# Token embedding, attention and mixture of experts on one core: VectorE's loop over the sequences starts at the attention's sums, and the score matmuls go round the four row groups

## The chip, the cores and the metric

One core of one Trainium2 chip runs the whole program. The metric is the device time of one execution in microseconds (us). Five engines work side by side, each through its own list of instructions: TensorE (PE; PEld is its weight load), VectorE (DVE), ScalarE (ACT), GpSimd (POOL) and SyncE (SP), which issues most transfers. They meet at semaphores.

## What is computed

```python
h = _L0_tok_ref(x, W, b)                      # 224x224 images, 4 shifted copies, 16x16 patches -> 196 tokens of 192
h = jnp.concatenate([h, txt], axis=1)         # + 77 text tokens: 32 sequences of 273 tokens
h = h + _L0_attn_ref(_layernorm(h), ...)      # block below
h = h + _L0_ffn_ref(_layernorm(h), ...)       # softmax router, top 2 of 8 experts, 192 -> 768 -> 192, exact gelu

# _L0_attn_ref: 12 heads of 16
latent = silu(rmsnorm(x) @ w_comp)            # 128
q, k, v = split(latent @ w_qkv)
q_f = elu(rope(rmsnorm(q))) + 1;  k_f = elu(rope(rmsnorm(k))) + 1
gate = clip(sigmoid(...latent @ w_reso...) * 1.2 - 0.1, 0.05, 0.95)
kv_states = cumsum(k_f v_f gate dt / (df + 1e-8)) * df          # along the sequence
z_states  = cumsum(k_f dt / (df + 1e-8)) * df
out = (q_f . kv_states) / clip(q_f . z_states, 1e-5)
x = x + rmsnorm(out) @ w_proj * silu(latent @ w_outgate)
return x + silu(rmsnorm(x) @ w1) * (rmsnorm(x) @ w2) @ w3
```

All of it is fp32. The running sums over the sequence are computed in three chunks of 91 tokens: inside a chunk as masked scores times values, across chunks through a state of keys times values.

## The kernel before, in words

The program is three blocks, one after another. `patches` makes the tokens from the images and writes them to memory. `sequences` takes the 32 sequences through attention and feed-forward, writes the result h to `out`, ranks the experts of every token and scatters its normed rows to their experts' places. `experts` works off tasks of 384 rows and adds to `out`. The change touches `sequences` alone.

`sequences` is a pipeline of four stages over periods. In period m, stage Front (latent, q, k, v, gate) has sequence m, Attention (scores, states, sums) has m - 1, Back (projection, feed-forward, residual) m - 2, and Tail (second norm, router, ranks) m - 3. `after` is the first norm's statistics for sequence m + 1. Each engine has a function `period(f, a, b, t, after)` in which its share of the four stages stands in an order written out by hand. The function `periods` (L485) calls it: three periods written out (`FIRST = 3`), then a loop of 14 turns with two periods in its body, then the rest written out. Two periods share a body because buffers alternate between two lanes. Every engine has its own loop, and at the end of a turn it jumps back to its body's first instruction; this jump is called a return below. 14 turns make 13 returns.

What the engines do in a period, where the change and the prediction touch it:

- VectorE (`period` from L843): `norm_in` of Tail (statistics of h2, L564 and L569), `Attention.state` (L724), the masks of score chunks 0 and 1 (`scores`, L732, four a chunk, one for each bank of `SC`), `norm_out` of Tail (L803), `project` (L758, L763), masks of chunk 2, `norm2` (L768), `top` of Tail (L809 to L823), the attention's `sums` (L740 to L742, reading what TensorE's `sums_t` wrote, L1247), `places` of Tail (L829 to L838), `head_norm` of Front (L662 onwards), the gate, the features (L705), statistics for `after` (L564 to L578), and Back's `residual` (L779, L780). The body's first instruction is that of `norm_in`, its last L780. L578 comes once a period.
- TensorE (`period` from L1316): `state` (L1210), `scores(0)` (L1223), transposes of att (L1154), `scores(1)`, `project` (L1160), `values(0)` (L1240), `scores(2)`, transposes of Tail's rows (L1154), `values(1)` (L1237, L1240), `logits` (L1300), `values(2)`, transposes for Back (L1154), then `sums_t` (L1247) with the transposes of Front's x between, `latent` (L1175), `qk` (L1181), `rest` (L1186, which waits for `att_done`, the end of VectorE's sums, since it writes into their banks), the feed-forward (`up` L1274, `down` L1281 and L1285) with the transposes of q and k (`qk_t`, L1196, which wait for VectorE's features) between.
- ScalarE copies transposed tiles out of PSUM (L992, L1004, L978), squares (L987) and applies the nonlinear functions; between L987 and VectorE's L768 stands GpSimd's root (L1086). GpSimd also issues the scatter (L1116) behind `places`.

A chunk's scores are 12 products of keys and queries, one for each head. Head 4g + r has its 16 features in the 32 partitions from 32r, so that its product uses row group r of TensorE's array, and goes to bank `SC[r]`, columns from 96g. For fp32 each product is two matmul instructions. VectorE masks one bank at a time, after `sc_mm` has told that the three products of the bank are made; for chunks 1 and 2, TensorE waits with `sc_d` until VectorE has read the bank.

## Time and profile before

| | us |
|---|---|
| median of 3 runs | 2371.04 |
| lowest, highest | 2366.2, 2375.33 |
| the profiled execution's own time | 2371.64 |
| its span, first to last instruction | 2369.8 |
| TensorE busy | 2133.8 (90%) |
| VectorE busy | 1374.4 (58%) |
| ScalarE busy | 1113.4 (47%) |
| GpSimd busy | 749.4 (32%) |
| granted TensorE clock, mean | 0.898 |

The span is one execution on the chip as the hardware profiler saw it. Busy time counts an engine's own instructions, not its waits, jumps and register operations. Matmuls overlap, so that a group's busy time is less than its count times the mean of one. The granted clock is the share of 2.4 GHz that TensorE was given; 0.50 is 1.2 GHz. An engine's idle time is named after what ended it, and "issue" stands where nothing that the profile shows did.

### The profile page before, as it was taken

Reading aid. Unit: us, or ns where it says so; the run is one execution under the profiler, and the core shown is the slowest. Engines: PE = TensorE matmul, PEld = TensorE weight load, DVE = VectorE, ACT = ScalarE, POOL = GpSimd, SP = SyncE. Lnnn points to the kernel's source line nnn. Section 1 sums busy time; section 2 is a strip of 40 time slices with the busy share of each in tenths; the row PEclk is TensorE's granted clock in tenths of the full one; section 3 lists DMA queues with packets and bytes.
Section 4 is the critical chain, followed back from the end, with each engine's and each line's share of the span. In section 5 each row is a group of like instructions: output and inputs, shape, how many; then the busy total and the mean of one; then the engine's idle time right before and its main releaser. Section 6 shows DMA issues by size and latency. Waiting matters only on the chain. (4 is left out here: it accounts for less than half of the span.)

```text
span 2369.8 us, 47088 instructions
## 1 busy us (share of the span) xinstructions
PE 2133.8 (90%) x15392; PEld 1829.5 (77%) x15392; DVE 1374.4 (58%) x4675; ACT 1113.4 (47%) x2542; POOL 749.4 (32%) x702
## 2 busy tenths in 40 slices
PE   4897699899999989999999999999479999999998
PEld 4885477777777777777777777777379999999998
DVE  4222557767676676778677676686334444444443
ACT  3553445545445454555445444454145454545442
POOL 4100013323223332334323332333224444444444
PEclk9998679989788798999888798799689999999999
DMA  9852101000000000101000000001278777777775
GB/s 230 170 125 53 27 12 30 26 22 27 20 22 27 24 22 22 29 22 32 21 21 26 23 22 23 28 22 30 66 177 184 184 183 183 184 185 185 185 186 105
DMA packets 211701, 187.41 MB, mean 79 GB/s; under 512 B 52533, under 2 KB 192793, under 8 KB 211545
## 3 DMA queue, kind: packets, MB, share of 16 engines
q1 hardware_dynamic: 179480, 157.11, 24.9%
q0 software_dynamic: 32112, 29.23, 8.1%
q14 instruction: 85, 0.69, 0.1%
q8 instruction: 24, 0.39, 0.1%
HBM read 140.31 MB, written 48.09 MB: 80 GB/s over the span
## 5 line engine op out<-in xcount | busy, mean ns | idle before, releaser
L1562 POOL DMA_INDIRECT out<-task_out,task_ids x159 | 265.0, 1667 | 392.3 <-DVE task_out L1495 335.6
L1116 POOL DMA_INDIRECT dispatched<-rows,dest x192 | 220.8, 1150 | 352.9 <-DVE rows L838 294.2
L1604 PE MATMUL psum<-task_w,task_hidden 128*128 128x192 f32 x1908 | 318.9, 326 | 0.5 <-DVE task_out L1493 0.5
L1604 PEld LDWEIGHTS psum<-task_w,task_hidden 128*128 128x128 f32 x1908 | 308.9, 190 | 0.8 <-issue 0.8
L1274 PE MATMUL psum<-back_t,w 96*128 96x273 f32 x1024 | 249.4, 396 | 0.0
L1274 PEld LDWEIGHTS psum<-back_t,w 96*128 96x128 f32 x1024 | 194.8, 191 | 49.3 <-issue 11.3
L1531 ACT ACTIVATE task_hidden<-psum,task_b 128x384 f32<-128x384 f32 x318 | 183.4, 580 | 81.7 <-PE psum L1593 80.1
L1521 ACT ACTIVATE task_w_hi<-task_w 128x768 fp32r<-128x768 f32 x106 | 83.8, 838 | 248.9 <-DMA task_b<-expert_b 248.9
L1223 PE MATMUL psum<-qk_feat_t 32*91 32x96 f32 x2304 | 168.8, 287 | 23.2 <-DVE scores L732 23.2
L1223 PEld LDWEIGHTS psum<-qk_feat_t 32*91 32x91 f32 x2304 | 151.0, 183 | 37.9 <-DVE scores L732 25.7
L992 ACT ACTIVATE back_t<-psum 96x546 f32<-96x546 f32 x64 | 39.8, 622 | 270.6 <-PE psum L1154 270.6
L732 DVE TENSOR_TENSOR scores<-psum,cst 91x273 f32<-91x273 f32 x384 | 147.8, 432 | 15.5 <-PE psum L1223 15.5
L352 PE MATMUL psum<-w_class,pixels_t 128*128 128x192 f32 (+1 forms) x840 | 140.9, 334 | 11.9 <-DVE pixels_t L255 11.8
L1493 DVE TENSOR_TENSOR task_out<-psum,task_b 128x192 f32<-128x192 f32 x159 | 56.8, 357 | 147.6 <-PE psum L1604 147.6
L1478 DVE TENSOR_TENSOR task_x_t_lo<-psum,task_x_t_hi 128x384 fp32r<-128x384 f32 x53 | 29.6, 558 | 191.3 <-ACT task_x_t_hi L1526 191.2
L352 PEld LDWEIGHTS psum<-w_class,pixels_t 128*128 128x128 f32 (+1 forms) x840 | 116.0, 163 | 25.7 <-issue 12.1
L1196 PE MATMUL psum<-cst,qk_feat 91*128 91x91 f32 x576 | 68.0, 257 | 72.3 <-DVE qk_feat L705 47.1
L1079 POOL TENSOR_TENSOR v_ext<-v,gate_tmp 91x576 f32<-91x576 f32 x32 | 37.3, 1164 | 290.6 <-DVE gate_tmp L699 290.6
L1196 PEld LDWEIGHTS psum<-cst,qk_feat 91*128 91x128 f32 x576 | 51.7, 146 | 95.8 <-DVE qk_feat L705 83.3
L1593 PE MATMUL psum<-task_x_t_hi,task_w_hi 128*128 128x384 f32 x318 | 115.4, 363 | 8.6 <-DVE task_x_t_tail L1481 8.6
L978 ACT ACTIVATE att_sum_t<-psum 128x273 f32<-128x273 f32 x96 | 37.8, 393 | 177.2 <-PE psum L1240 177.2
L1086 POOL TENSOR_TENSOR rstd<-mean_square,minus_half 91x3 f32<-91x3 f32 x64 | 55.4, 866 | 203.0 <-ACT squares L987 197.4
(213 smaller groups left out, 4914.3 us busy)
## 6 DMA issues: line engine op xcount, KB each, us to landing
task_w<-in_ffn_w SPq DMA_DIRECT2D x53, 576.0 KB, 4.1
task_w<-in_ffn_w SPq DMA_DIRECT2D x53, 384.0 KB, 4.5
task_w<-in_ffn_w SPq DMA_DIRECT2D x106, 192.0 KB, 4.5
pixels<-in_x SPq DMA_DIRECT2D x28, 672.0 KB, 11.6
task_rows<-dispatched SPq DMA_DIRECT2D x53, 288.0 KB, 3.3
h<-tokens SPq DMA_DIRECT2D x34, 204.8 KB
h_again<-tokens SPq DMA_DIRECT2D x34, 204.8 KB
out<-h SPq DMA_DIRECT2D x32, 204.8 KB
```

The lines of the kernel that those rows point to most:

```text
L352: last = nc.tensor.matmul(bank[r0:r1, 0:D], xt[:, u % 2, hh, c * 128 + r0:c * 128 + r1], wv[:, hh, rowclass[hh], col, c * D:(c + 1) * D], ...
L732: V.tensor_tensor(sm[:, q % 2, r, :].rearrange("p (g t) -> p g t", g=GR), bank[SC[r]][0:CH, 0:GR * CW].rearrange("p (g t) -> p g t", g=GR) ...
L1116: PO.indirect_dma_start(out=mem.xs, out_offset=bass.IndirectOffsetOnAxis(ap=di[:, t.lane, q, j:j + 1], axis=0), in_=row[:, t.lane, j, q, : ...
L1196: last = TR(bank[QT[q] + kk][:, g * CH:(g + 1) * CH], qf[:, h0:h0 + 4, :].rearrange("p h d -> p (h d)"), ident)
L1223: last = MM(bank[SC[r]][0:CH, g * CW:(g + 1) * CW], qt[32 * r:32 * r + 32, 1, g, q * CH:(q + 1) * CH], qt[32 * r:32 * r + 32, 0, g, q * CH ...
L1274: last = MM(bank[FB[m] + j][:, 0:L], w12[:, kk, j, m * 128:(m + 1) * 128], xb[:, kk, :], start=(kk == 0), stop=(kk == 1))
L1493: V.tensor_tensor(ys[:, p, q, :], DOWN[q % 2][:, 0:D], b2[:, p, :], ALU.add).then_inc(y_add, 1)
L1521: nc.scalar.activation(w1s[0][:, p, kk, :], w1[:, p, kk, :], ACT.Copy).then_inc(w1_hi, 1)
L1531: nc.scalar.activation(hid[:, p, m, :], UP[m % 4][:, 0:T], ACT.Gelu, bias=b1[:, p, m:m + 1]).then_inc(gelu, 1)
L1562: nc.gpsimd.indirect_dma_start(out=out, out_offset=bass.IndirectOffsetOnAxis(ap=ids[:, u % 4, q:q + 1], axis=0), in_=ys[:, p, q, :], in_of ...
L1593: last = MM(UP[m % 4][:, 0:T], w1s[w][:, p, kk, m * 128:(m + 1) * 128], xts[x][:, p, :], start=(n == 0), stop=(n == len(parts) - 1))
L1604: last = MM(DOWN[q % 2][:, 0:D], hid[:, p, m, q * 128:(q + 1) * 128], w2[:, p, m, :], start=(m == 0), stop=(m == NM - 1))
```

## The change

`periods` takes two functions, `begin` and `end`, in place of one. An engine's period is `begin` and then `end`. The loop's body is now `end, begin, end, begin` of the periods: the first `begin` stands ahead of the loop, and the last `end` behind it. All engines but VectorE pass `none` for `begin` and their old `period` for `end`. VectorE's `period` is cut in two behind `t.top()`. Tail counts its links (`tail_step`) with a number k that its two halves must continue, so the second half is made with k = 6 (`TOP`). A period's missing stages at the start and end of the run are now found by one rule (`at_edge`).

In `Attention.scores` of TensorE, the loop over the three columns g is now outside and the loop over the four row groups r inside. The waits for VectorE's reads (`sc_d`) stand before the four products with g = 0, and the increments of `sc_mm` behind the four with g = 2.

```diff
-        def periods(eng, period):
+        none = lambda *stages: None
+
+        def periods(eng, begin, end):
...
+            def at_edge(m):
+                given = lambda s, k: s if 0 <= m - k < B else None
+                return [given(s, k) for s, k in zip(stages(0, m), (0, 1, 2, 3, -1))]
             for m in range(FIRST):
-                f, a, b, t, after = stages(0, m)
-                period(f, a if m > 0 else None, b if m > 1 else None, None, after)
+                begin(*at_edge(m))
+                end(*at_edge(m))
+            begin(*at_edge(FIRST))
             with eng.Fori(0, LOOPS) as i:
-                for u in range(2):
-                    period(*stages(i, FIRST + u))
...
+                for u in range(FIRST, FIRST + 2):
+                    end(*stages(i, u))
+                    begin(*stages(i, u + 1))
+            end(*at_edge(FIRST + 2 * LOOPS))
+            for m in range(FIRST + 2 * LOOPS + 1, B + 3):
+                begin(*at_edge(m))
+                end(*at_edge(m))
...
-            periods(sp, period)
+            periods(sp, none, period)
...
-                def __init__(self, t):
-                    self.n, self.lane, self.k, self.wait = t.n, t.lane, 0, waiter(dve, t.n)
+                TOP = 6
+
+                def __init__(self, t, k):
+                    self.n, self.lane, self.k, self.wait = t.n, t.lane, k, waiter(dve, t.n)
...
-            def period(f_, a_, b_, t_, after):
-                f, a = f_ and Front(f_), a_ and Attention(a_)
-                b, t = b_ and Back(b_), t_ and Tail(t_)
+            def period_begin(f_, a_, b_, t_, after):
+                a, b, t = a_ and Attention(a_), b_ and Back(b_), t_ and Tail(t_, 0)
                 if t:
                     t.norm_in()
...
                 if t:
                     t.top()
+
+            def period_end(f_, a_, b_, t_, after):
+                f, a = f_ and Front(f_), a_ and Attention(a_)
+                b, t = b_ and Back(b_), t_ and Tail(t_, Tail.TOP)
                 if a:
                     a.sums(0, 2, 0)
...
-            periods(dve, period)
+            periods(dve, period_begin, period_end)
...
-                    for r in range(4):
-                        if q:
-                            self.wait(sc_d, 4 * (q - 1) + r, 4 * NCH)
-                        for g in range(GR):
-                            last = MM(bank[SC[r]][0:CH, g * CW:(g + 1) * CW], qt[32 * r:32 * r + 32, 1, g, q * CH:(q + 1) * CH],
-                                      qt[32 * r:32 * r + 32, 0, g, q * CH:q * CH + CW], start=True, stop=True)
-                        last.then_inc(sc_mm, 1)
+                    for g in range(GR):
+                        for r in range(4):
+                            if q and g == 0:
+                                self.wait(sc_d, 4 * (q - 1) + r, 4 * NCH)
+                            product = MM(bank[SC[r]][0:CH, g * CW:(g + 1) * CW], qt[32 * r:32 * r + 32, 1, g, q * CH:(q + 1) * CH],
+                                         qt[32 * r:32 * r + 32, 0, g, q * CH:q * CH + CW], start=True, stop=True)
+                            if g == GR - 1:
+                                product.then_inc(sc_mm, 1)
```

VectorE at the end of its loop's body, in the program before (register operations stand among the rows; what follows the jump is the first period written out behind the loop):

```order
L578 TENSOR_SCALAR minus_mean<-mean_var 91x6
L779 TENSOR_TENSOR h<-h_plus_x,psum 91x2x192
L780 TENSOR_TENSOR h<-h_plus_x,psum 91x192
L493 REGISTER_ALU
L493 COMPARE_AND_BRANCH
L564 BN_STATS bn<-h 91x6 x3
```

And in the changed program:

```order
L833 TENSOR_TENSOR one_hot<-cst,top_f 91x48
L803 REGISTER_ALU
L835 TENSOR_TENSOR picked<-one_hot 91x24
L501 REGISTER_ALU
L501 COMPARE_AND_BRANCH
L750 TENSOR_TENSOR den<-psum,den_limit 91x24
```

The jump stood between Back's residual and Tail's statistics, and stands now between Tail's `top` (L823 before is L835 now) and the attention's sums (L740 before is L750 now).

TensorE in the loop, `scores(1)` in the program before (two of its four groups), with what each waits for:

```order
L1223 MATMUL psum<-qk_feat_t 91x96 [waits score_masked]
L1223 MATMUL psum<-qk_feat_t 91x96 x2
L477 REGISTER_ALU
L1223 MATMUL psum<-qk_feat_t 91x96 [waits score_masked]
L1223 MATMUL psum<-qk_feat_t 91x96 x2
```

And all of it in the changed program:

```order
L1238 MATMUL psum<-qk_feat_t 91x96 [waits score_masked]
L477 REGISTER_ALU
L1238 MATMUL psum<-qk_feat_t 91x96 [waits score_masked]
L477 REGISTER_ALU
L1238 MATMUL psum<-qk_feat_t 91x96 [waits score_masked]
L477 REGISTER_ALU
L1238 MATMUL psum<-qk_feat_t 91x96 [waits score_masked]
L1238 MATMUL psum<-qk_feat_t 91x96 x8
L1175 MATMUL psum<-w_proj,back_t 91x192 [waits att_t_copied]
```

Two products used to follow each wait; now the four waits come first, with one product each, and eight products follow the last of them.

## Rows read from the trace of the kernel before

**Rows 1.** The profile's page, part 1: busy us (share), instructions.

```profile
PE 2133.8 (90%) x15392; PEld 1829.5 (77%) x15392; DVE 1374.4 (58%) x4675; ACT 1113.4 (47%) x2542; POOL 749.4 (32%) x702
```

**Rows 2.** Windows: stretch, length; busy PE, PEld, DVE, ACT, POOL; clock; DMA share, GB/s.

```profile
430.00:1630.00 1200.00, 1113.63 (x8747) 879.41 (x8746) 858.91 (x3260) 592.70 (x1593) 377.75 (x430) 0.87 0.08 24
```

**Rows 3.** Windows, same columns: a period without a return of VectorE's loop, all 13.

```profile
928.61:967.63 39.02, 36.47 (x328) 29.08 (x327) 31.60 (x123) 21.86 (x61) 13.15 (x16) 1.00 0.10 27
...
sum 506.66, PE 473.50 PEld 377.44 DVE 410.72 ACT 283.64 POOL 179.48; mean PE 36.42 PEld 29.03 DVE 31.59 ACT 21.82 POOL 13.81
```

**Rows 4.** Windows, same columns: two periods with a return, and all 13.

```profile
425.54:468.23 42.69, 38.40 (x327) 30.36 (x326) 31.50 (x124) 21.74 (x60) 15.89 (x16) 0.96 0.09 25
...
875.47:928.61 53.14, 49.43 (x326) 38.54 (x325) 32.37 (x124) 22.26 (x60) 13.82 (x16) 0.71 0.07 20
...
sum 656.51, PE 605.78 PEld 474.81 DVE 417.94 ACT 287.18 POOL 186.64; mean PE 46.60 PEld 36.52 DVE 32.15 ACT 22.09 POOL 14.36
```

**Rows 5.** Waits: who waited for whom, us in total, times, longest.

```profile
DVE bn L564 <- issue: 29.8, 13, 2.5
...
PE psum L1223 <- DVE scores L732: 23.2, 13, 2.0
```

**Rows 6.** Timeline (start us, us, instruction, idle before), VectorE, at a return.

```profile
971.73 0.87 DVE L564 BATCH_NORM_STATS2 bn<-h 91x6 f32<-91x192 f32 x3 [2.23 <-issue]
```

**Rows 7.** Timeline, TensorE, at the same return.

```profile
968.38 2.17 PE L1210 MATMUL psum<-v_ext,qk_feat 91*128 91x128 f32 x18
...
971.88 0.68 PE L1154 MATMUL psum<-cst,att 91*96 91x91 f32 x6
974.27 2.54 PE L1223 MATMUL psum<-qk_feat_t 32*91 32x96 f32 x24 [1.72 <-DVE scores L732]
976.74 3.95 PE L1160 MATMUL psum<-w_proj,back_t 96*91 96x192 f32 x12
```

**Rows 8.** Windows, columns of rows 2: after two returns.

```profile
881.00:912.00 31.00, 29.70 (x197) 22.80 (x198) 15.17 (x55) 9.26 (x26) 4.60 (x7) 0.51 0.05 14
...
973.60:980.30 6.70, 6.03 (x35) 5.42 (x36) 4.24 (x12) 0.92 (x3) 1.13 (x4) 0.50 0.00 0
```

**Rows 9.** Timeline, TensorE, a period without a return.

```profile
931.57 1.46 PE L1223 MATMUL psum<-qk_feat_t 32*91 32x96 f32 x24
...
934.97 2.19 PE L1160 MATMUL psum<-w_proj,back_t 96*91 96x192 f32 x12
937.08 0.69 PE L1240 MATMUL psum<-scores,v_ext 91*32 91x91 f32 x24
...
944.62 0.68 PE L1154 MATMUL psum<-cst,x_n 91*96 91x91 f32 x6
```

**Rows 10.** Timeline, VectorE, the same period, first half.

```profile
932.66 1.47 DVE L732 TENSOR_TENSOR scores<-psum,cst 91x273 f32<-91x273 f32 x4
934.33 1.48 DVE L732 TENSOR_TENSOR scores<-psum,cst 91x273 f32<-91x273 f32 x4 [0.20 <-PE psum L1223]
...
937.27 1.06 DVE L758 SCALAR_TENSOR_TENSOR x<-psum,rstd,out_gate 91x192 f32<-91x192 f32 x3 [0.59 <-PE psum L1160]
...
942.46 1.78 DVE L768 TENSOR_SCALAR x_n<-x,rstd 91x192 f32<-91x192 f32 x3 [1.94 <-POOL rstd L1086]
```

**Rows 11.** Timeline, VectorE, the same period, from top to the head norm.

```profile
945.98 0.18 DVE L823 TENSOR_TENSOR picked<-one_hot 91x24 f32<-91x24 f32 x1
947.12 0.18 DVE L740 TENSOR_TENSOR den<-psum,den_limit 91x24 f32<-91x24 f32 x1 [0.96 <-PE psum L1247]
...
948.59 0.35 DVE L742 TENSOR_TENSOR att<-psum,den 91x192 f32<-91x192 f32 x1
...
951.17 0.55 DVE L662 TENSOR_REDUCE qk_ss<-qk_sq 91x24 f32<-91x384 f32 x1 [0.77 <-ACT qk L954]
```

**Rows 12.** Timeline, TensorE, the same period, second half.

```profile
951.15 2.34 PE L1186 MATMUL psum<-w_latent,latent 128*91 128x432 f32 x6
...
963.31 0.69 PE L1196 MATMUL psum<-cst,qk_feat 91*128 91x91 f32 x6 [1.14 <-DVE qk_feat L705]
```

More of the change, by code:

```diff
@@ L483, in __init__ @@
                 self.n, self.lane, self.half = i * 2 + m, m % 2, i + m // 2
-        def periods(eng, period):
+        none = lambda *stages: None
+        def periods(eng, begin, end):
             def stages(i, m):
-                return [Seq(i, m - d) for d in range(4)] + [Seq(i, m + 1)]
+                seq = lambda d: Seq(i, m - d)
+                return seq(0), seq(1), seq(2), seq(3), seq(-1)
+            def at_edge(m):
+                given = lambda s, k: s if 0 <= m - k < B else None
+                return [given(s, k) for s, k in zip(stages(0, m), (0, 1, 2, 3, -1))]
             for m in range(FIRST):
-                f, a, b, t, after = stages(0, m)
-                period(f, a if m > 0 else None, b if m > 1 else None, None, after)
+                begin(*at_edge(m))
+                end(*at_edge(m))
+            begin(*at_edge(FIRST))
             with eng.Fori(0, LOOPS) as i:
-                for u in range(2):
-                    period(*stages(i, FIRST + u))
-            for m in range(FIRST + 2 * LOOPS, B + 3):
-                f, a, b, t, after = stages(0, m)
-                period(f if m < B else None, a if m - 1 < B else None, b if m - 2 < B else None, t, after if m + 1 < B else None)
+                for u in range(FIRST, FIRST + 2):
[5 more added lines that the diff above has]
+                end(*at_edge(m))
         @block.sync
@@ L1054, in period @@
                     f.qk_t()
-            periods(act, period)
+            periods(act, none, period)
         @block.gpsimd
@@ L1141, in _ @@
             pool.wait_ge(tables, 2)
-            periods(pool, period)
+            periods(pool, none, period)
         @block.tensor
@@ L1388, in period @@
                     b.down_last()
-            periods(pe, period)
+            periods(pe, none, period)
 def experts(nc, mem, I, out):
```

## The prediction

> **What bounds the kernel now.** The page's first part names TensorE: busy 2133.8 of 2369.8 us [rows 1]. The windows by stage show that the sequences hold half of the time, and that TensorE is busy for 1113.6 of 1200 us there while the granted clock averages 0.87 [rows 2]. So two things cost time in this stage: the little that TensorE waits, and a clock that is not always at its upper level. An average hides how they are tied together, so I cut the stage into its 32 periods, from one VectorE L578 (the one instruction that comes once in each) to the next.
>
> The periods alternate. VectorE's loop body holds two. The 13 that hold no return of VectorE's loop last 506.66 us together, 38.97 each, all at granted clock 1.00 [rows 3]. The 13 that do hold one last 656.51 us, 50.5 each. The cheapest takes 42.69 us at clock 0.96; nine take 53.0 to 53.2 at 0.71; three lie between. One short and one long stand there, with the sum over all 13 [rows 4]. **The excess is 656.51 - 506.66 = 149.85 us**, and it is the whole subject here.
>
> Where it starts is in the list of waits: VectorE stood 29.8 us in 13 times before L564, released by nothing that the profile shows ("issue"), and TensorE stood 23.2 us in 13 times before the score matmuls L1223, for VectorE's L732 [rows 5]. The timeline shows one such return: after L780 the next instruction of VectorE, the first of the body, starts at 971.73, behind 2.23 us of nothing [rows 6]. That instruction begins the statistics of h2, and the masks of the scores stand behind it. TensorE has transposed att (L1154) by 972.56, needs the score banks that VectorE has not read, and idles 1.72 us [rows 7]. Right after this idle time the granted clock is 0.50, which is the lower level, 1.2 GHz: L1160 takes 3.95 us there [rows 7, 8] and 2.19 in a period without a return [rows 9]. In this period the low stretch is 6.7 us long; in the commoner kind the clock stays at 0.51 for 31 us, with TensorE busy for 29.7 of them [rows 8]. Periods without a return have idle times of TensorE too, the longest 1.14 us ahead of L1196 [rows 12], and keep 1.00 throughout. So the 13 returns cost 149.85 us: 13 x 3.72 = 48 as the cheapest pays them (42.69 - 38.97), the other 101 from longer stays at 1.2 GHz.
>
> **The change, part one: VectorE's loop starts at the sums.** No arithmetic is added or removed and VectorE's order stays. Only the point moves at which it jumps back: from ahead of L564 to between the last instruction of `top` (L823) and the first of `sums` (L740). The other engines are given `none` for the first half, so their loops return where they did; no queue and no DMA of theirs moves. TensorE's own return lies ahead of L1210, and that row has no idle time before it [rows 7].
>
> At the old place the 2.23 us go, and with them the 1.72 us of TensorE. What is late next there is what a period without return shows: VectorE waits for nothing but 0.20 us until its masks of chunk 1 (the second L732) [rows 10]. I take the full 149.85 us off, since the 13 periods without a return are the same program without that wait. Bounds: 48 us, if only the bubble and the shortest stay go, and 149.85.
>
> At the new place VectorE is idle anyway for 0.96 us, since L740 waits for TensorE's L1247 [rows 11]. L823 ends at 946.16; 2.23 us later is 948.39, against 947.12 now: **1.27 us late.** Who waits for the sums? TensorE's L1186 writes into their banks and waits for them; the last of them ends at 948.94 [rows 11] and L1186 starts at 951.15 [rows 12], so that of 2.2 us 0.9 stay spare. Behind the sums stand `places` and then L662, which now waits 0.77 us for ScalarE [rows 11]; its second and third copy wait for ScalarE too, more shortly. That absorbs 0.77 us and a little more of the 1.27. I take 0.3 us that are left, and that they arrive undiminished at L1196, where TensorE waits for VectorE already (1.14 us becomes 1.4 [rows 12]). 13 x 0.3 = 4 us added; bounds 0 and 13 x 1.27 = 17.
>
> GpSimd's scatter is issued up to 1.3 us later in these periods; it is busy for 14 to 16 us of such a period [rows 4], so this is costed at nothing.
>
> How dear a return is may be argued otherwise. The Trainium skill's page "Advanced Engine Details and Errata", section "Control Flow Timing", gives about 108 ns for a compare-and-branch. By that a return would disappear in the 0.96 us at the new place and my term of +4 us would be 0, the sum 4 us lower. The trace disagrees with it as a price for the whole return: 2.23 us idle, 13 times. The measurement decides.
>
> **Part two: the scores go round the row groups.** A chunk's 12 products are 24 matmul instructions of 32 rows. Today three products of one group of rows follow each other, and the 24 take 1.46 us [rows 9]. The nearest row for four parts of the array taken in turn is L1240, 24 instructions with 91 columns that go round the four column groups: 0.69 us [rows 9]. So a chunk may lose 0.77 us, three chunks 2.3 us per period, and nothing if row groups do not overlap better than now. The Trainium skill's "TensorE: Matmul & The Clock Gate", section "Part 3: Packing small matmuls — row/col tiling", gives 3.07 times for four row groups; 1.46/3.07 = 0.48 us a chunk would be the estimate by that page. [...]
>
> What reaches the end is less, for each chunk by its own reason.
> - Chunk 0: TensorE then transposes att and stands before chunk 1, which needs banks that VectorE is still reading. The gain turns into waiting.
> - Chunk 1: the price. Before, group r waited for VectorE's read r alone, and its three products ran while VectorE read the next bank. Now the first four products wait for reads 0 to 3 in turn, and the eight others come after all of them; so VectorE's first mask of chunk 1 can begin only after its last of chunk 0 plus a third to two thirds of a chunk and its latency. Its wait of 0.20 us [rows 10] becomes some 0.6. VectorE has 0.59 us to spare before L758 [rows 10], so that the later x1 does not move.
> - Chunk 2: the gain. It ends 0.77 us earlier, so do the transposes of the rows, ScalarE's copy L1004, and behind it in ScalarE's order the squares of x1 that GpSimd's root and VectorE's L768 wait for (L768 waits 1.94 us today [rows 10]); TensorE reaches its next L1154 after them, now at 944.62 [rows 9]. All that follows moves with it.
>
> I take 0.65 us per period, in some 30 periods: **19.5 us less**; bounds 0 and 2.3 x 30 = 69.
>
> **The sum.** The profiled execution took 2371.64 us (span 2369.8 and 1.8 around it), 0.6 above the median of the three shown. 2371.6 - 149.9 - 19.5 + 4 = 2206. The clock will not behave perfectly: TensorE now waits a little before chunk 1 in every period and longer before L1196 in 13, and the periods are shorter, so they meet the chip's control at other moments than the ones the trace shows. I allow 18 us for it: one long stay at 14.1 (53.1 - 39.0) and one of the cheapest at 3.7. **Forecast: 2224 us.**
>
> **Rivals.**
> 1. *The clock finds another place to fall.* At the returns TensorE's wait before L1196 grows from 1.14 towards 1.14 + 1.27 = 2.4 us, beyond the 1.72 after which it falls today. For it: sparse work stands on both sides of that gap. Against: 0.77 us and more of slack lies ahead of it, and what follows (L1285, L1210) is dense. If the lower level comes back as often and as long as now, in nine periods at 53.1 - 42.7 = 10.4 us each, the time is 2206 + 94 = 2300; with all 13 it is 2341.
> 2. *The new score order gives nothing.* No overlap gained, and the wait for four banks costs what TensorE and VectorE saved: 0 instead of 19.5, or 0.45 us per period lost (13). The time is 2224 + 19.5 = 2244 to 2257.
> 3. *Slower.* The handshake of chunk 1 starves TensorE in every period. If its idle time before chunk 1, after the faster chunk 0, reaches the 1.72 us seen at a return, the clock falls in both kinds of period: the 13 returns keep their price and the 13 others pay 14.1 each, 183 us: 2371.6 + 183 - 19.5 = 2535. The point that decides is that idle time. By the rows, chunk 0 starts at 931.57 [rows 9]; with 0.7 us for it and 0.6 for the transposes TensorE is there at 932.9. VectorE's four masks of chunk 0 run from 932.66 for 1.47 us [rows 10], so the first bank is free at about 933.1 and the last at 934.1: one idle time of 0.2 us, then four products spread over 1.0.
> 4. *The return is not moved off the path*: if it delays L740 by so much that L1186 and L662 take all of it, and the clock falls there, the effects trade places and the time stays at 2371. The 0.96, 0.9 and 0.77 us of slack speak against it.
>
> **How the numbers follow.** Forecast 0.64 (2195 to 2250), rival 1 0.16, rival 2 0.10, rival 3 0.05, rival 4 0.05. The low end is 2206 with chunks that give 1 us per period instead of 0.65, 2195; the high end takes in rival 2 and most of rival 1, 2330. A measurement of this kernel tells 0.5%, 12 us, from no change. Faster by more than that: 0.64 + 0.16 + 0.10 = 0.90. Within it 0.05, slower 0.05.
>
> **What would show it.** VectorE's idle times by "issue" stand before L740, 13 of them and over 2 us long, and none before L564. TensorE's waits before the score matmuls for VectorE are many and short, not 13 of 1.7 us. All periods last 38 to 39.5 us at clock 1.00, two or three excepted. A chunk of 24 score matmuls takes 0.7 to 0.8 us where it doesn't wait. L1196's wait at a return is 1.2 to 1.6 us. The prediction is wrong if 1.2 GHz is still granted for 30 us in most pairs of periods, or if a period without a return is not shorter than 38.97.

## The result, and the profile after

| us | before | after |
|---|---|---|
| median (4 runs each, on one chip) | 2373.18 | 2198.8 |
| lowest, highest | 2366.2, 2389.1 | 2197.31, 2200.88 |
| the profiled execution's own time | 2371.64 | 2199.16 |
| its span | 2369.8 | 2197.3 |
| granted TensorE clock, mean | 0.898 | 0.959 |

The ratio is 0.9336, with a 95% interval of 0.9288 to 0.9383: **6.6% faster**. The ratios, here and in the table of the experiments, leave out executions in a slower state, while the medians count all, so that a ratio isn't the quotient of two medians shown. The quotient of these two would be 0.9265, a little outside the interval; the changed kernel once more, on another chip, has a ratio of 0.9381. The forecast was 2224 us, 25 more than came, and the measured time lies in the range of 2195 to 2250 near its low end. Lines of `sequences` have moved by 10 to 16: VectorE's L564 is now L574, L578 is L588, L732 is L742, L740 is L750; TensorE's L1223 is L1238, L1196 is L1211, L1154 is L1169.

The first part of the page, answering to [rows 1], has less of TensorE and nearly the same of the others. The instructions are the same in number:

```profile
PE 1969.8 (90%) x15392; PEld 1687.5 (77%) x15392; DVE 1360.2 (62%) x4675; ACT 1109.8 (51%) x2542; POOL 760.2 (35%) x702
```

The windows by period, with the columns of [rows 3, 4]: first two periods that hold a return of VectorE's loop, and the sum of all 13; then two without one, the second shown being one of three exceptions, and the sum of all 13.

```profile
411.60:450.21 38.61, 35.44 (x327) 27.65 (x326) 31.13 (x123) 22.00 (x61) 15.69 (x16) 1.00 0.10 28
567.48:606.03 38.55, 35.42 (x327) 27.61 (x326) 31.12 (x123) 21.98 (x60) 15.69 (x16) 1.00 0.10 28
...
sum 502.42, PE 462.38 PEld 359.93 DVE 404.82 ACT 284.15 POOL 203.99; mean PE 35.57 PEld 27.69 DVE 31.14 ACT 21.86 POOL 15.69
```

```profile
450.21:488.18 37.97, 35.21 (x327) 27.42 (x326) 31.59 (x124) 21.66 (x60) 13.14 (x16) 1.00 0.10 28
527.05:567.48 40.43, 37.84 (x332) 29.68 (x331) 31.68 (x123) 22.14 (x63) 13.14 (x16) 0.95 0.09 26
...
sum 501.34, PE 466.06 PEld 363.65 DVE 411.02 ACT 283.08 POOL 173.96; mean PE 35.85 PEld 27.97 DVE 31.62 ACT 21.78 POOL 13.38
```

So the 172.5 us between the two spans are: the periods with a return, 656.51 - 502.42 = 154.1; those without, 506.66 - 501.34 = 5.3; and 13.1 ahead of them (the first of these windows starts at 373.56 where it started at 386.64). Behind the last one both take 820.0 us. Ten of the 13 periods without a return last 37.92 to 38.04 us, 0.99 less than before's 38.97. Three last 40.4 to 40.7. The 13 with a return last 38.55 to 38.87, about 0.6 more than one without.

These two figures shift a little against each other, by the mark that I count from. L588 is late in a period with a return, so that in a period without one VectorE's residual comes 0.97 us behind the mark instead of 1.16 before the change. About 0.2 us of work is thereby counted to the period with the return. What a return costs is read from pairs, below.

The list of waits shows where the return went and what TensorE still waits for (compare [rows 5]):

```profile
PE psum L1211 <- DVE qk_feat L715: 58.9, 32, 9.2
...
DVE den L750 <- issue: 37.9, 13, 3.1
...
PE psum L1238 <- DVE scores L742: 5.4, 28, 0.5
```

No wait by "issue" is left before L574. VectorE's timeline at a return: the first instruction behind it is L750, after 3.13 us of nothing, and L672 follows the places without a wait. In [rows 11] these two waits were 0.96 and 0.77.

```profile
504.60 0.18 DVE L835 TENSOR_TENSOR picked<-one_hot 91x24 f32<-91x24 f32 x1
507.90 0.18 DVE L750 TENSOR_TENSOR den<-psum,den_limit 91x24 f32<-91x24 f32 x1 [3.13 <-issue]
...
511.17 0.16 DVE L850 TENSOR_SCALAR rows<-top_w 91x3 f32<-91x3 f32 x1
511.24 1.00 DVE L672 TENSOR_REDUCE qk_ss<-qk_sq 91x24 f32<-91x384 f32 x2
```

TensorE's timeline in the same period, answering to [rows 7, 9, 12]. A chunk of scores takes 0.75 us, the idle time of 1.72 is one of 0.17, and later L1211 waits for 1.85 us:

```profile
491.06 0.75 PE L1238 MATMUL psum<-qk_feat_t 32*91 32x96 f32 x24
491.73 0.68 PE L1169 MATMUL psum<-cst,att 91*96 91x91 f32 x6
492.57 1.77 PE L1238 MATMUL psum<-qk_feat_t 32*91 32x96 f32 x24 [0.17 <-DVE scores L742]
494.28 2.19 PE L1175 MATMUL psum<-w_proj,back_t 96*91 96x192 f32 x12
...
497.01 0.75 PE L1238 MATMUL psum<-qk_feat_t 32*91 32x96 f32 x24
...
522.72 0.69 PE L1211 MATMUL psum<-cst,qk_feat 91*128 91x91 f32 x6 [1.85 <-DVE qk_feat L715]
523.25 0.88 PE L1297 MATMUL psum<-w,ffn_hidden 128*91 128x192 f32 x4
```

The windows on both sides of 523.9 show what this wait does: the clock is 1.00 before and 0.50 behind it.

```profile
516.00:523.80 7.80, 5.95 (x34) 4.81 (x32) 7.56 (x27) 6.26 (x11) 5.53 (x4) 1.00 0.13 37
523.90:530.60 6.70, 6.58 (x29) 5.79 (x28) 3.23 (x18) 3.12 (x10) 3.56 (x4) 0.50 0.00 0
```

That is one of the three exceptions: a return late in one period lengthens the period after it. At each of the 13 returns TensorE waits 1.63 to 1.87 us before L1211, and 1.08 to 1.14 in a period without one. Four falls in all followed, three of 6.8 us and one of 3.4, behind waits of 1.85, 1.87, 1.65 and 1.76.

### The profile page after: what moved, and what is told of

Its sections match the earlier page's. It is cut to its first block and busy times, and to the rows that moved or that the text cites. A ratio compares the mean times of both kernels' runs of the same rounds, so it can differ in the third digit from the quotient of the medians.

```text
span 2197.3 us, 47088 instructions
## 1 busy us (share of the span) xinstructions
PE 1969.8 (90%) x15392; PEld 1687.5 (77%) x15392; DVE 1360.2 (62%) x4675; ACT 1109.8 (51%) x2542; POOL 760.2 (35%) x702
## 5 line engine op out<-in xcount | busy, mean ns | idle before, releaser
L1131 POOL DMA_INDIRECT dispatched<-rows,dest x192 | 232.4, 1211 | 322.7 <-DVE rows L850 263.7
L742 DVE TENSOR_TENSOR scores<-psum,cst 91x273 f32<-91x273 f32 x384 | 142.2, 429 | 25.1 <-PE psum L1238 25.0
L1211 PE MATMUL psum<-cst,qk_feat 91*128 91x91 f32 x576 | 71.4, 266 | 77.0 <-DVE qk_feat L715 58.9
L1211 PEld LDWEIGHTS psum<-cst,qk_feat 91*128 91x128 f32 x576 | 54.6, 152 | 100.7 <-DVE qk_feat L715 98.7
L1011 ACT ACTIVATE silu_h<-psum 128x273 f32<-128x273 f32 x128 | 51.0, 398 | 139.5 <-PE psum L1290 139.1
L1094 POOL TENSOR_TENSOR v_ext<-v,gate_tmp 91x576 f32<-91x576 f32 x32 | 37.2, 1164 | 239.2 <-DVE gate_tmp L709 239.2
L1487 DVE TENSOR_TENSOR task_w_lo<-task_w,task_w_hi 128x768 fp32r<-128x768 f32 x106 | 96.9, 955 | 29.7 <-ACT task_w_hi L1537 28.0
L1238 PE MATMUL psum<-qk_feat_t 32*91 32x96 f32 x2304 | 107.1, 262 | 5.5 <-DVE scores L742 5.4
L1609 PE MATMUL psum<-task_x_t_lo,task_w_hi 128*128 128x384 f32 x318 | 107.8, 339 | 0.0
```

What stands on the lines that cost most here:

```text
L742: V.tensor_tensor(sm[:, q % 2, r, :].rearrange("p (g t) -> p g t", g=GR), bank[SC[r]][0:CH, 0:GR * CW].rearrange("p (g t) -> p g t", g=GR) ...
L1131: PO.indirect_dma_start(out=mem.xs, out_offset=bass.IndirectOffsetOnAxis(ap=di[:, t.lane, q, j:j + 1], axis=0), in_=row[:, t.lane, j, q, : ...
L1211: last = TR(bank[QT[q] + kk][:, g * CH:(g + 1) * CH], qf[:, h0:h0 + 4, :].rearrange("p h d -> p (h d)"), ident)
L1238: product = MM(bank[SC[r]][0:CH, g * CW:(g + 1) * CW], qt[32 * r:32 * r + 32, 1, g, q * CH:(q + 1) * CH], qt[32 * r:32 * r + 32, 0, g, q * ...
L1487: V.tensor_tensor(w1s[1][:, p, kk, :], w1[:, p, kk, :], w1s[0][:, p, kk, :].bitcast(f32), ALU.subtract).then_inc(w1_lo, 1)
L1609: last = MM(UP[m % 4][:, 0:T], w1s[w][:, p, kk, m * 128:(m + 1) * 128], xts[x][:, p, :], start=(n == 0), stop=(n == len(parts) - 1))
```

## The experiments

The theory: the time came from taking VectorE's 2.23 us away from sparse work of TensorE, behind which the chip granted 1.2 GHz. Its rivals: that any return, or any such idle time of VectorE, costs the clock; that the new score order did it, by shortening the waits; and that the chip would have behaved so anyway. "Periods" in the table are the sums of the same 13 + 13 windows as above, by profiled execution. "Falls" are the stretches at clock 0.50 from the start of the first window to the end of `sequences`.

| kernel | median, us | ratio to before (95%) | with return, us | without, us | falls |
|---|---|---|---|---|---|
| changed kernel | 2198.8 | 0.9336 (0.9288 to 0.9383) | 502.4 | 501.3 | 4 |
| the same once more | 2202.4 | 0.9381 (0.9337 to 0.9426) | 503.1 | 500.4 | 5 |
| loop alone | 2229.58 | 0.9494 (0.9379 to 0.9609) | 513.4 | 507.4 | 4 |
| score order alone | 2347.23 | 0.9995 (0.9957 to 1.0032) | 656.9 | 495.8 | 13 |
| 2.4 us at the old place | 2412.89 | 1.0284 (1.0146 to 1.0422) | 640.5 | 539.7 | 20 |
| 2.4 us at the new place | 2210.71 | 0.9468 (0.941 to 0.9526) | 502.9 | 500.2 | 5 |
| loop cut before `top` | 2253.79 | 0.9585 (0.9466 to 0.9704) | 529.8 | 530.7 | 15 |
| loop cut behind L821 | 2271.13 | 0.9713 (0.9652 to 0.9773) | 504.4 | 558.7 | 8 |
| the same, new order in chunk 2 | 2211.24 | 0.9412 (0.9368 to 0.9457) | 507.4 | 497.4 | 0 |
| new order in chunk 2 alone | 2215.65 | 0.9492 (0.9446 to 0.9538) | 505.4 | 504.1 | 6 |
| chunk 1 in the old order | 2209.02 | 0.9465 (0.9421 to 0.9508) | 503.2 | 506.6 | 8 |
| four periods in the body | 2209.16 | 0.9395 (0.9342 to 0.9449) | | | 6 |

The kernel before had medians of 2355.19, 2344.38 and 2353.33 us on the three chips used for these, so the ratios count, more than the times. All edits below are against the changed kernel.

### One part of the change without the other

**The loop alone** has TensorE's old score order:

```diff
-                    for g in range(GR):
-                        for r in range(4):
-                            if q and g == 0:
+                    for r in range(4):
+                        if q:
...
+                        for g in range(GR):
...
```

> Part one alone: VectorE's loop starts at the sums, the scores in their old order. Theory (each part acts by itself, the loop's start through the clock): periods without a return stay at 38.97 us, those with one cost 0.6 more at granted clock 1.00, VectorE idles about 3.1 us before L750 thirteen times. Time = changed kernel + 30 x 0.99 = 2229, range 2220 to 2250 with a few falls of the clock. Rival (the shorter score chunks are what keeps the clock up): the clock falls at most returns again, 2290 or more.

Measured: 2229.58 us. A period without a return in which no clock falls, the sum of the 13, and the sum of the 13 with one:

```profile
857.47:896.27 38.80, 36.24 (x327) 28.91 (x326) 31.59 (x124) 21.64 (x60) 13.14 (x16) 1.00 0.10 28
...
sum 507.44, PE 474.28 PEld 378.78 DVE 410.57 ACT 284.03 POOL 174.01; mean PE 36.48 PEld 29.14 DVE 31.58 ACT 21.85 POOL 13.39
...
sum 513.39, PE 476.67 PEld 381.77 DVE 404.89 ACT 283.63 POOL 203.99; mean PE 36.67 PEld 29.37 DVE 31.15 ACT 21.82 POOL 15.69
```

The periods with a return last 39.44 to 39.60; of the old excess of 149.85 us 6 are left, and no score matmul waits for VectorE any more in these windows. VectorE's wait by "issue" before L750 is 37.2 us in 13 times. Four falls of 3.4 us remain. A pair of periods at clock 1.00 takes 39.44 + 38.80 = 78.24 us, where two periods without a return took 2 x 38.97 = 77.94 before: the return costs 0.3 us at the new place.

**The score order alone** has VectorE's loop and its stages as before:

```diff
-            with eng.Fori(0, LOOPS) as i:
-                for u in range(FIRST, FIRST + 2):
-                    end(*stages(i, u))
-                    begin(*stages(i, u + 1))
+            with eng.Fori(0, LOOPS) as i:
+                for u in range(2):
+                    period(*stages(i, FIRST + u))
```

> Part two alone: the scores go round the row groups, VectorE's loop starts at the norm. Theory: the return's 2.2 us keep TensorE idle before chunk 1, now for 1.72 + 0.77 = about 2.4 us, the clock falls at every return, periods without one take 37.98 us: 2371 - 30 = 2341, range 2290 to 2370. Rival (the denser chunks cure the clock without the move): 2250 or less, with few falls.

Measured: 2347.23 us, no change against before. The sum of its 13 periods without a return:

```profile
sum 495.82, PE 459.83 PEld 358.68 DVE 410.51 ACT 283.53 POOL 173.98; mean PE 35.37 PEld 27.59 DVE 31.58 ACT 21.81 POOL 13.38
```

They are 0.83 us shorter than before's (495.82 against 506.66, by 13), so the order does shorten the work. The 13 periods with a return are as long as ever, 656.9 against 656.5. TensorE's timeline at one of them (window 509 to 520; line numbers of before) tells why: it is through chunk 0 earlier and waits for longer.

```profile
511.31 0.75 PE L1223 MATMUL psum<-qk_feat_t 32*91 32x96 f32 x24
511.99 0.68 PE L1154 MATMUL psum<-cst,att 91*96 91x91 f32 x6
515.10 2.31 PE L1223 MATMUL psum<-qk_feat_t 32*91 32x96 f32 x24 [2.44 <-DVE scores L732]
517.34 3.19 PE L1160 MATMUL psum<-w_proj,back_t 96*91 96x192 f32 x9
```

1.72 has become 2.44, and behind it 1.2 GHz is granted for 27.3 us here, for 23.9 or 27.3 in every one of the 13. So the parts don't add up: the order brings 27 to 31 us once the loop has been moved (2229.58 to 2202.4 or 2198.8), and nothing measurable before.

### The same delay, at the old place and at the new one

Five products that nobody reads (2.42 us of VectorE; a return's idle time before L564 was 2.3 on the mean) stand first ahead of Tail's norm, in those periods that held the return before. The kernel keeps its return at the new place besides:

```diff
                 if t:
+                    if t.lane == 0:
+                        for k in range(5):
+                            V.tensor_tensor(fill[:, k, :], mem.cst[0:CH, 0:NQK], mem.cst[0:CH, 0:NQK], ALU.mult)
                     t.norm_in()
```

> The changed kernel with five multiplications of a scratch tile (0.47 us apart, 2.35 us) on VectorE ahead of the tail's statistics in every second period, where the loop used to return. Nothing reads the scratch. Theory (what costs is TensorE's idle time before chunk 1 of the scores and the clock that falls after it, whatever delays VectorE): the clock falls again at those periods, each costs 3.7 to 14 us more: 2250 to 2370. Rival (the loop's return itself lowers the clock or costs the time): about 13 to 16 x 2.35 = 31 to 38 us, clock at 1.00, 2230 to 2237.

Measured: 2412.89 us, some 214 more than the changed kernel and more than before. VectorE's and TensorE's timelines at one of them (the two kernels with the products have L742 and L1238 some lines lower):

```profile
622.63 2.42 DVE L861 TENSOR_TENSOR filler<-cst 91x384 f32<-91x384 f32 x5
624.98 0.87 DVE L575 BATCH_NORM_STATS2 bn<-h 91x6 f32<-91x192 f32 x3
```

```profile
627.44 1.77 PE L1242 MATMUL psum<-qk_feat_t 32*91 32x96 f32 x24 [2.39 <-DVE scores L743]
629.14 4.15 PE L1179 MATMUL psum<-w_proj,back_t 96*91 96x192 f32 x12
```

Work of VectorE does there what its return did: TensorE waits 2.39 us, and L1179 takes 4.15 us instead of 2.19. That is above the range that I expected (2250 to 2370). One reason is in the windows: five periods without a delay also have low clock, for 20.5 us each (they last 46.6 us). In these five, as in the other eight, TensorE waits 0.38 or 0.39 us before chunk 1, as with the cuts below.

Now the same five ahead of the sums, in the periods without a return, so that every period has a delay there:

```diff
+                if t and t.lane == 1:
+                    for k in range(5):
+                        V.tensor_tensor(fill[:, k, :], mem.cst[0:CH, 0:NQK], mem.cst[0:CH, 0:NQK], ALU.mult)
                 if a:
                     a.sums(0, 2, 0)
```

> The changed kernel with the same five scratch multiplications (2.35 us) on VectorE, now ahead of the sums, in the periods without a return. Theory (the place decides: here the delay is taken up by VectorE's own waits, and nothing of TensorE's sparse work waits for it): these periods grow from 37.98 to 38.3 to 38.7, clock mostly at 1.00: 2199 + 14 x 0.5 = 2206, range 2200 to 2225. Rival (2.35 us of VectorE cost the same wherever they stand): about 2400, as with the filler ahead of the norm.

Measured: 2210.71 us, 8 to 12 above the changed kernel in medians, on another chip. The profiled execution is the shortest of the four (2205.65), and in it the delay costs nothing at this place. A window of a period with it, and the sum of the 13:

```profile
454.00:491.95 37.95, 35.20 (x327) 27.39 (x326) 33.56 (x128) 21.63 (x60) 16.00 (x16) 1.00 0.10 28
...
sum 500.17, PE 464.74 PEld 362.58 DVE 436.46 ACT 283.58 POOL 207.07; mean PE 35.75 PEld 27.89 DVE 33.57 ACT 21.81 POOL 15.93
```

VectorE is busy for 2 us more (33.56 against 31.59) in a period as long as before. **The same 2.4 us cost over 200 us at one place and at most 12 at the other.** The place decides, not the jump. One thing the pair leaves open: the delay stood in the periods with the return the first time and in those without it the second time. A delay at the new place on top of the return there was not tried.

### Other places for the return

If 3.13 us are too long at L750, the loop might be cut where more issued work lies ahead. The next two put the cut ahead of `top`, and behind its first instruction L821, which frees the bank that TensorE waits for. In the second, that copy becomes a function `read` of its own:

```diff
-                TOP = 6
+                TOP = 2
...
                 if b:
                     b.norm2()
-                if t:
-                    t.top()
...
                 b, t = b_ and Back(b_), t_ and Tail(t_, Tail.TOP)
+                if t:
+                    t.top()
```

> VectorE's loop cut one step earlier, between norm2 (L778, three instructions, 1.78 us) and the router's top. Theory (the jump runs ahead while instructions that are already issued still run, so its idle time is about 2.8 us less the work issued before it): idle of 1.0 to 1.6 us before L821 instead of 3.13 before L750; what is left is taken up by the wait for L1263, periods with a return fall from 38.6 to about 38.1, the three falls of the clock go: 2199 - 8 - 6 = 2185, range 2182 to 2195. Rival (a return costs 3 us wherever it stands): VectorE idles 3 us before L821, no gain, 2199.

> VectorE's loop cut behind the copy of the logits (L821), the first instruction of top; the copy is issued while the three L778 still run. Theory (the jump's idle time shrinks by the work issued ahead of it, as in cut_top, 1.27 us; cut_top lost because TensorE's transposes for Back wait for that copy, and no longer do here): VectorE idles about 1.3 us before L825, the wait before L750 shrinks by as much, periods with a return fall from 38.6 to 38.1, TensorE waits 1.2 us instead of 1.85 before L1211, no fall of the clock there: 2199 - 6 - 7 = 2186, range 2180 to 2198. Rival (any return inside these 10 us lowers the clock): falls at most returns as in cut_top, 2230 or more.

Both missed by far: 2253.79 and 2271.13 us. What they were made for came about. VectorE's waits by "issue", of the first and of the second:

```profile
DVE logits L821 <- issue: 16.5, 13, 1.5
```

```profile
DVE top_logits L827 <- issue: 21.1, 13, 1.7
```

That is 1.27 and 1.62 us for a return, against 2.9 at L750 (for the second I had expected 1.3). But in the first, L821 is late, and TensorE's transposes L1169 need its bank:

```profile
862.12 0.68 PE L1169 MATMUL psum<-cst,x_n 91*96 91x91 f32 x6 [0.99 <-DVE logits L821]
```

0.99 us, amid short matmuls, is followed there by a fall of 3.4 us. At 11 of the 13 returns one follows, of 3.4 to 10.2 us; four periods without a return have low clock for 20.5 us besides. In the second kernel that wait doesn't exist; its periods with a return sum to 504.4, where the changed kernel has 502.4, instead of getting shorter as expected. Its loss is in periods **without** a return: 7 of 13 last 46.5 to 47.9 us. TensorE's timeline and the windows of one:

```profile
470.45 1.77 PE L1242 MATMUL psum<-qk_feat_t 32*91 32x96 f32 x24 [0.39 <-DVE scores L742]
472.15 3.44 PE L1179 MATMUL psum<-w_proj,back_t 96*91 96x192 f32 x12
```

```profile
472.90:493.40 20.50, 20.35 (x162) 15.71 (x160) 9.93 (x36) 4.64 (x14) 2.44 (x4) 0.50 0.04 10
```

An idle time of 0.39 us before chunk 1 came ahead of it; in the changed kernel it is 0.20 in a period without a return and 0.17 in one with. The wait alone doesn't decide: all 13 periods without a return have this 0.39 or 0.40 us. The first six of them have a long stretch of low clock, one later has 3.4 us, one 23.9, and five have none. With the old, slower chunk 0 TensorE doesn't wait there at all (loop alone); this is the place of rival 3. The last of this series takes the speed out of chunk 0 (and 1), and keeps it in chunk 2:

```diff
+                    if q == 2:
+                        for g in range(GR):
+                            for r in range(4):
...
+                    else:
                         for r in range(4):
...
+                            for g in range(GR):
```

> cut_read (the loop cut behind the copy of the logits) with the new score order for chunk 2 alone. Theory (cut_read loses because TensorE idles 0.39 us before chunk 1 between sparse groups, and the clock falls there in periods without a return; with chunk 0 in the old order TensorE has no idle time there): no falls in those periods, 38.1 to 38.3 each, periods with a return 38.2 to 38.8: 2195 to 2215. Rival (the stretch is as sparse either way; whether the clock falls hangs on when the periods meet it): long periods of 46 us again, 2240 or more.

Measured: 2211.24 us, and no fall in these 26 periods. The sum of the 13 without a return:

```profile
sum 497.36, PE 464.18 PEld 367.94 DVE 412.19 ACT 282.84 POOL 174.00; mean PE 35.71 PEld 28.30 DVE 31.71 ACT 21.76 POOL 13.38
```

L1215 (the L1211 of this kernel) waits 1.08 to 1.15 us with a return and without, and no score matmul waits before chunk 1. It is still no better than the changed kernel beside it (2202.4): its periods are 0.3 us longer, and the stretch of low clock ahead of the windows, which begin at 385.8, is longer. So the two kinds of fall each went with their wait: those of the changed kernel with 1.63 to 1.87 us before L1211, those of the cuts with 0.39 before chunk 1. In the changed kernel nine of 13 returns pass without a fall, two of them with waits of 1.81 and 1.83 us. What makes the difference between one return and the next, of equal waits, was not found.

Where the clock stays at 1.00, the cut behind L821 is itself the dearer one. A pair of periods, one with a return and one without, takes 77.0 us in the first kernel with this cut, and 76.54 (38.56 + 37.98) in the changed kernel, whose return has the longer idle time. In the last kernel a pair takes 77.25, and 76.88 in the kernel with the same score order and the return at L750 (next section). The idle time of the return, 1.6 us against 2.9, doesn't tell its price.

### Which chunk gives the gain

The changed kernel with the new order in chunk 2 alone (the edit above, by itself), and with the old one in chunk 1 alone (the same with `if q != 1`):

> The changed kernel with the new score order for chunk 2 alone; chunks 0 and 1 as before. Theory (the gain reaches the end through chunk 2, 0.7 of the 0.99 us a period; the other two turn into waiting for VectorE): periods without a return 38.1 to 38.3 instead of 37.98, 2199 + 30 x 0.2 = 2205, range 2200 to 2212. Rival (all chunks give their share): 38.6 and 2220.

> The changed kernel with the old order for chunk 1 alone, whose new order makes VectorE wait 0.67 instead of 0.20 us. Theory (that wait is free, since VectorE's L768 needs TensorE's L1175 in any case): 37.98 stays within 0.1, 2196 to 2202. Rival (the handshake of chunk 1 costs what VectorE waits longer): 37.5 a period, 2185.

Measured: 2215.65 and 2209.02 us, both above the ranges expected (2200 to 2212, 2196 to 2202), though the lengths of the periods came as the theories say. In the first the periods without a return, where no clock falls, last 38.06 to 38.19, in the second 37.98; the loop alone has 38.80 and the changed kernel 37.98. So chunk 2 gives 0.7 of the 0.82 us, chunk 0 the little that is left, and chunk 1 nothing; nor does its handshake cost anything. Both times are above the changed kernel's by the clock. The larger part lies ahead of the windows, which begin at 385.15 and 381.24 us instead of 373.56 and 376.99: the last long stretch of low clock there is 37.5 and 34.1 us instead of 20.5. The rest, 6 us each, is in the windows, with six and eight falls against four and five. Whether the edits have a part in either isn't shown. The falls of the first stand behind waits of 1.70 to 1.87 us before L1211, as this one, with 6.8 us at 1.2 GHz behind it:

```profile
766.76 0.69 PE L1211 MATMUL psum<-cst,qk_feat 91*128 91x91 f32 x6 [1.86 <-DVE qk_feat L715]
```

### Fewer returns, and the changed kernel again

The number of returns was halved by four periods in the body, run seven times:

```diff
-    FIRST, LOOPS = 3, (B - 4) // 2
+    FIRST, LOOPS = 3, (B - 4) // 4
...
-                for u in range(FIRST, FIRST + 2):
+                for u in range(FIRST, FIRST + 4):
```

> The changed kernel with four periods in the loop's body and seven turns instead of fourteen: six returns. Theory (a return costs VectorE 3.1 us each time, 0.6 of them on the path, and the longer wait before L1211 is where the clock still falls): seven periods less at 38.6, 2199 - 4, and half of the falls, -4: 2191, range 2187 to 2200. Rival (the cost is one of fetching the body, which is twice as long): no gain or a loss, 2199 to 2210.

> The changed kernel itself, beside the others on the same chip. Every theory: 2197 to 2203, four falls of the clock or thereabouts. It tells how much of the 10 to 17 us by which q1_old, q2_only and fill_top stand above it is the chip's and not the edit's.

Measured: 2209.16 us (2199.7 to 2239.19) for the longer body, 2202.4 (2200.61 to 2209.55) for the changed kernel beside it. Three of the six executions of the longer body took 2199.7 to 2202.1, as long as the changed kernel, and three 2216 to 2239. Nothing was won, and a steady loss isn't shown either. The profile is of the longest of the six, so it can tell of waits, but not of what this kernel commonly costs. The waits in it, first VectorE's, then TensorE's:

```profile
DVE den L750 <- issue: 8.7, 3, 2.9
```

```profile
PE psum L1225 <- issue: 9.0, 6, 1.8
```

VectorE shows three such waits before L750, instead of 13; the other three returns fall into low clock, where L750 waits for TensorE. But TensorE's own return, which had no idle time ahead of L1225 with two periods in the body [rows 7], has 1.3 to 1.8 us here, all six times. After three of them 1.2 GHz is granted for 30.7 us. TensorE's body has 650 matmuls with two periods and 1300 with four; why the longer one has this idle time was not tested.

This kernel gives one more figure. A pair of its periods without any return takes 76.10 us at clock 1.00, against 76.54 for a pair with a return in the changed kernel: 0.44 us for a return, in place of the 0.3 that the loop alone gave.

## Why the prediction was right, and where its sizes were off

**The excess of the returns, -149.85: right.** The loop alone shows it: its 26 periods take 513.39 + 507.44 = 1020.8 us, before's 656.51 + 506.66 = 1163.2. That is 142.3 less; the 7.5 us that are missing are about what the return costs at the new place (4) and what four falls of 3.4 us cost (3). Nothing of it hangs on the jump as such: a delay of equal length at the old place brought the falls back, and at the new one it cost little.

**The wait at the new place, +4: measured +4 to +6, but not on the way that was given.** The step that failed is "L823 ends at 946.16; 2.23 us later is 948.39": I took the idle time of a return from the old place. There L564 begins 2.23 us behind the two instructions of the residual; at L750, behind a dozen short ones, the gap is 2.9 on the mean and up to 3.13, behind L778 (1.78 us of work) 1.27, behind that and the copy L821 1.62. A jump of one length, partly covered by work already issued, would fit the first three; the fourth was put at 1.3 by it. No run tests this idea further. L750 is late by up to 3.13 - 0.96 = 2.17 us instead of 1.27. The 0.77 of slack at L672 was used up as argued, and L1211 waits 1.63 to 1.87 us instead of the 1.4 (1.2 to 1.6) put down: 0.5 to 0.75 more than without a return, where I had 0.3. By the pairs only 0.3 to 0.44 us of it reach the end, 13 times. So the sum came out by two errors in line, a lateness put too low and a part that TensorE's later waits take up, which I didn't have.

**The score order, -19.5: about -22.** A chunk of scores went from 1.46 to 0.75 us, 0.71 less where 0.77 was put, and the chain that carries it through chunk 2 was right. At the 0.65 per period that I chose stands 0.83 (the order alone against before) or 0.82 (the changed kernel against the loop alone); that makes 22 us in the 26 windows and the period before them. The 0.99 between 38.97 and 37.98 isn't all the order's: 0.17 came with the loop (38.97 to 38.80), by the mark that moved. From VectorE's residual on, L768, now L778, comes 0.84 earlier in the period. VectorE's wait of 0.20 us ahead of chunk 1's masks became 0.67, put at 0.6, and cost nothing, as the experiment with chunk 1 says too.

The Trainium skill's "TensorE: Matmul & The Clock Gate", section "Part 3: Packing small matmuls — row/col tiling", gives 3.07 times for four row groups with 512 columns; 0.48 us a chunk is the estimate by it. Measured are 0.75 us, 1.95 times, with 96 columns. The old order may have had some overlap already, where one row group followed another; no run separates that.

The Trainium skill's "Advanced Engine Details and Errata", section "Control Flow Timing", with about 108 ns for a compare-and-branch, does not describe a whole return of VectorE: 1.27 to 3.13 us idle, by what lies ahead of it. By the page's figure the term would have been 0; measured are 4 to 6 us.

**The allowance for the clock, +18: measured about +8**, 7.6 of it for three falls of 6.8 us (501.34 - 13 x 37.98). Their place is the one that rival 1 named, L1196 (now L1211); only they are short and few, so that its 2300 us are out. Rival 1's point of decision, the 1.72 us, was too simple: waits from 1.63 to 1.87 are sometimes followed by a fall there and mostly not.

**Not forecast: -12.2 ahead of the windows, half of it luck.** Two periods with low clock there became cheaper (41.34 and 49.23 us are now 39.06 and 41.79), 9.7 us; I had looked at 26 of the 32 periods and left the others alone. In all kernels with the new order in chunk 0 the longer of the two takes 45.75 us or less, where the loop alone has 49.1, so some 3.5 us come with the order. The rest doesn't: with the loop cut before `top` the same work in the same order takes 41.53 and 45.65 us. And 2.5 us more lie ahead of the first L588, most of all in `patches`, where nothing was changed. In the other kernels the first window starts between 377.0 (the changed kernel again) and 396.6, so this part is not firm.

The sum: -12.2 there, -3 by the scores and -10 by the clock are the 25 us between 2224 and 2199. Nothing of it is the return's.

**The rivals.** Rival 2 is out in the changed kernel, and true of the order by itself, for another reason than it gave: the return and its falls took up what the order saved. Rival 3's place turned out to be real. The sum of rows gave one idle time of 0.2 us, and 0.17 to 0.20 was measured, with no fall there; but 0.39 was followed by falls of 20.5 us in the two cuts and with the delay at the old place, in 4 to 7 of 13 periods. It was nearer than its chance of 0.05 says, and its deciding point of 1.72 us was too high. Rival 4 is out.

## What to carry to other kernels

Ask of a loop's jump which engine is working sparsely behind it, and put it where that engine has dense work in hand: a few instructions of equal length, tried at both places, tell the price before the loop is rebuilt. An order that makes one group of matmuls faster gains only when what follows isn't waiting for something else, so try it together with the change that removes this wait. Where the clock has two levels, judge a wait of TensorE by what it does on both sides of it, and time also the version that looks better: two cuts here made the return's idle time shorter and took 55 to 70 us longer, nearly all by the clock. And when periods are compared, check that the mark they are counted from hasn't moved itself; a pair that holds one of each kind is safe from that.

## What the runs showed of the hardware that was not expected

- The idle time of VectorE's return depends on what stands before it: 1.27 us behind L778, 1.62 behind L778 and L821, 2.2 to 2.5 before L564, and 2.9 on the mean behind some twelve instructions of 0.1 to 0.3 us.
- An idle time of 0.39 us of TensorE, between transposes and score matmuls, stood ahead of 20 us or more at 1.2 GHz in 7 of 13 periods with the cut behind L821, in five of 13 with the delay at the old place and in four with the cut before `top`; in the others, at the same 0.39, it did not. The 1.1 us before L1211, among the feed-forward's matmuls, had no fall behind them in the changed kernel.
- At 1.2 GHz TensorE stays there although it is busy: 20.35 of 20.50 us. A fall of 20.5 us lengthens a period by 8.3 us (46.6 against 38.27), one of 6.8 us by 2.5 to 2.7, one of 3.4 us by 0.7 behind L1211 (39.55 against 38.80) and 1.7 behind chunk 1 (39.91 against 38.26).
- Falls can repeat in step with the program: with the score order alone they alternate between 23.9 and 27.3 us, 13 times, and the periods between 49.7 and 51.5.
- TensorE's loop return showed no idle time with two periods (650 matmuls) in the body and 1.3 to 1.8 us with four (1300), six times of six in the one profile taken.
- A return of VectorE with 2.9 us of idle time lengthens a pair of periods by 0.3 to 0.44 us at L750; with 1.6 us, behind L821, the pair is 0.4 to 0.5 us longer still.
